# Moving three low-part subtractions of GpSimd in a decoder block with a mixture of experts

**Profile.** One profiled execution on the slowest core, in us unless ns is written; L12 is line 12 of the kernel. 1 busy time (PEld: TensorE's weight loads), 2 busy tenths in 40 slices (PEclk: granted clock), 3 DMA queues, 4 the chain that ended last, 5 costly groups with the idle time before them and its releaser, 6 DMA issues.

```text
span 57.4 us, 1288 instructions; the slowest of 8 cores (56.5 to 57.4 us)
## 1 busy us (share of the span) xinstructions
PE 51.6 (90%) x451; PEld 41.9 (73%) x451; DVE 43.8 (76%) x126; ACT 29.1 (51%) x74; POOL 26.3 (46%) x40
## 2 busy tenths in 40 slices
PE   4999799989999999989999999999199999999920
PEld 1333479669998955665685989998199999999910
DVE  1906749999994399998988597899999986753840
ACT  0462353299999999589796459134004214034000
POOL 4604395086969903399556539995062000000000
PEclk9999999999999999999999999999999999999998
DMA  0687799999998951000000000000000000000012
GB/s 0 159 224 142 216 292 239 279 273 315 309 311 283 384 224 38 0 0 6 0 11 0 0 0 0 0 0 11 0 0 0 0 0 0 0 0 0 0 34 58
DMA packets 1896, 5.46 MB, mean 95 GB/s; under 512 B 355, under 2 KB 995, under 8 KB 1763
## 3 DMA queue, kind: packets, MB, share of 16 engines
q1 hardware_dynamic: 1597, 5.11, 30.2%
q10 hardware_dynamic: 294, 0.28, 2.2%
HBM read 5.26 MB, written 0.13 MB: 94 GB/s over the span
## 4 chain that ended last, share of the span: by engine, by line
PE 58%; DVE 14%; POOL 6%; DMA 6%; ACT 6%; issue 5%; DVEq 0%; ACTq 0%; POOLq 0%
PE banks L826 13%; PE banks L910 11%; DMA x<-in_x 6%; PE banks L631 5%; PE banks L621 3%; POOL fold L431 3%; PE banks L726 2%; PE banks L708 2%; PE banks L736 2%; DVE gate L1187 2%; POOL rstd L394 2%; PE banks L614 2%; DVE x L1162 2%; POOL fold L433 2%; PE banks L673 2%
## 5 line engine op out<-in xcount | busy, mean ns | idle before, releaser
L571 ACT ACTIVATE silu<-banks 128x512 f32<-128x512 f32 x8 | 4.8, 595 | 12.9 <-PE banks L826 9.7
L910 PE MATMUL banks<-w,hid 128*128 128x128 f32 x72 | 9.5, 276 | 1.2 <-DVE hid L1146 1.2
L910 PEld LDWEIGHTS banks<-w,hid 128*128 128x128 f32 x72 | 8.7, 191 | 1.4 <-DVE hid L1146 1.4
L826 PE MATMUL banks<-x_hi,w_in_hi 128*128 128x256 f32 x32 | 9.4, 300 | 0.1
L408 POOL TENSOR_TENSOR w_in_lo<-w_in,w_in_hi 128x512 fp32r<-128x512 f32 x6 | 7.6, 1282 | 3.8 <-DVE weight L1208 2.6
L826 PE MATMUL banks<-x_hi,w_in_lo 128*128 128x256 f32 x32 | 8.8, 278 | 0.0
L826 PE MATMUL banks<-x_lo,w_in_hi 128*128 128x256 f32 x32 | 8.4, 278 | 0.0
L1146 DVE TENSOR_TENSOR hid<-banks,silu 128x512 f32<-128x512 f32 (+1 forms) x9 | 5.6, 628 | 3.4 <-ACT silu L571 3.4
L826 PEld LDWEIGHTS banks<-x_hi,w_in_hi 128*128 128x128 f32 x32 | 6.0, 189 | 0.2 <-issue 0.2
L826 PEld LDWEIGHTS banks<-x_hi,w_in_lo 128*128 128x128 f32 x32 | 6.1, 190 | 0.0
L826 PEld LDWEIGHTS banks<-x_lo,w_in_hi 128*128 128x128 f32 x32 | 5.8, 188 | 0.0
(11 more groups left out here) (167 smaller groups left out, 113.3 us busy)
## 6 DMA issues: line engine op xcount, KB each, us to landing
w_in<-in_w_in SPq DMA_DIRECT2D x3, 768.0 KB, 10.5
w<-in_w SPq DMA_DIRECT2D x1, 1152.0 KB, 15.4
outp<-in_outp SPq DMA_DIRECT2D x1, 704.0 KB, 6.0
cross<-in_cross SPq DMA_DIRECT2D x1, 288.0 KB, 6.4
kv<-in_kv SPq DMA_DIRECT2D x1, 256.0 KB, 4.5
wqkv<-in_wqkv ACTq DMA_DIRECT2D x1, 192.0 KB, 4.6
x<-in_x SPq DMA_DIRECT2D x1, 128.0 KB, 3.3
out<-x SPq DMA_DIRECT2D x2, 64.0 KB, 1.6
```

Source lines behind the costliest of these rows:

```text
L571: act.activation(silu[:, e % 2], h1_bank[e % 2].rearrange("q (f n) -> q f n", f=FCH), ACT.Silu).then_inc(silu_done, 1)
L826: return mm(dst[:, TOK * f:TOK * f + TOK], w[:, e, which, 128 * f:128 * f + 128], x_part[:, :], start=start, stop=stop, skip_group_check=True)
L910: m = mm(down_bank[e % 2][t], hid[:, e % 2, f, tile(t)], w2[:, e, f, :], start=(f == 0), stop=(f == FCH - 1), skip_group_check=True)
```

**Timings so far.**

| | before |
|---|---|
| median of 3 runs | 59.12 us (59.07 to 60.08) |
| profiled execution, its time | 59.07 us |
| profiled execution, its span on the slowest core | 57.4 us (all cores 56.5 to 57.4) |
| mean granted TensorE clock, all cores | 0.996 to 1.000 |
| TensorE busy | 51.6 us, 90% of the span |
| VectorE busy | 43.8 us, 76% |
| ScalarE busy | 29.1 us, 51% |
| GpSimd busy | 26.3 us, 46% |
| chain that ended last | PE 58%, DVE 14%, POOL 6%, DMA 6%, ACT 6%, issue 5% |

**Reference program.**

```python
x = x + L0_attn_ref(layernorm(x), ...)
x = x + L0_xattn_ref(layernorm(x), ctx, ctx, mask, Wq, Wk, Wv, Wo, bo)     # 16 heads, softmax over 64 keys
xf = layernorm(x).reshape(-1, 128)
gates = sigmoid(xf @ Wg)                                                    # 8 experts
vals, idx = top_k(gates, 2)
vals = vals / vals.sum(axis=-1, keepdims=True)
w = zeros((T, 8)).at[arange(T)[:, None], idx].add(vals)
shared = silu(xf @ Ws1) * (xf @ Ws3) @ Ws2
h = silu(einsum('td,edf->tef', xf, We1)) * einsum('td,edf->tef', xf, We3)   # FF = 256
x = x + (shared + einsum('tef,efd,te->td', h, We2, w)) / 3
```

**Modification.** GpSimd's low part of expert 2 goes between the two scales of the cross attention's queries, that of expert 3 takes the place of expert 2's (behind the softmax sums), and that of expert 4 waits for the seventh rank step. VectorE takes the maxima of piece 2 ahead of tile 1's variance, normalises tile 1 ahead of tile 0's low part, and fills the constant -0.5 in GpSimd's stead.

```diff
-LOW_EARLY, LOW_FOLDED, LOW_NORM, LOW_POOL = 2, 3, 5, 6
+LOW_EARLY, LOW_SCALED, LOW_WIDENED, LOW_RANKED, LOW_POOL = 2, 3, 4, 5, 6
+RANKED = 7
...
             pool.memset(zero[:, :], 0.0).then_inc(warm_ready, 1)
-            pool.memset(neg_half[:, :], -0.5).then_inc(half_ready, 1)
...
                 pool.tensor_tensor(q_scale[:, t:t + 1], var_eps[1][:, t:t + 1], neg_half[:, :], ALU.pow).then_inc(rstd_done[1], 1)
+                if t == 0:
+                    low_weights(range(LOW_EARLY, LOW_SCALED))
...
             pool.wait_ge(inv_widened, NT)
-            low_weights(range(LOW_EARLY, LOW_FOLDED))
+            low_weights(range(LOW_SCALED, LOW_WIDENED))
...
             pool.tensor_tensor(gate_e.ap(), euler[:, :].unsqueeze(2).broadcast_to([128, NT, EXPERTS]), neg_logit.ap(), ALU.pow).then_inc(gate_exp, 1)
-            low_weights(range(LOW_FOLDED, LOW_NORM))
+            pool.wait_ge(gate_step, RANKED)
+            low_weights(range(LOW_WIDENED, LOW_RANKED))
             pool.wait_ge(weight_ready, 1)
-            low_weights(range(LOW_NORM, LOW_POOL))
+            low_weights(range(LOW_RANKED, LOW_POOL))
...
             dve.memset(all_ones[:, :], 1.0).then_inc(ident_ready, 1)
+            dve.memset(neg_half[:, :], -0.5).then_inc(half_ready, 1)
...
             row_max(1)
+            row_max(2)
             norm_var(1, 1)
-            row_max(2)
             scale_var(1)
...
             normalise(0)
+            normalise(1)
             low_part(0)
-            normalise(1)
```

**Predicted.** The prediction took a VectorE chain to bound the kernel around the change, TensorE afterwards; closing TensorE's 1.24 us gap plus about 0.1 us of restart, less small costs, netted -1.3 us: 57.8 us, range 57.4 to 58.5.

**After the run.** Run time went down by 2.7%.

The changed kernel takes 57.57 us (median of 4 runs, 57.47 to 57.73); the kernel before took 59.28 us beside it (4 runs, 59.07 to 60.08). The ratio is 0.9726 (95% interval 0.9676 to 0.9776): faster by 1.3 to 1.9 us.

A forecast was written before the change was run, and what follows sets the result against it.

The forecast's parts named there:

- VectorE was held by GpSimd: Rank steps ahead of expert 2's `hid`: sum 1 + e (1.19 us) and first comparison (1.03 us) stretched by GpSimd's low parts.
- 1.75 us would be freed on VectorE: Rank steps: sum and comparison shrink by 1.0 + 0.75 us, so expert 2's `hid` starts near 38.9 instead of 40.66 us.
- only TensorE's wait of 1.24 us, with some 0.1 us for its restart, would be gained: TensorE before expert 2's second product: the whole 1.24 us gap closes, plus about 0.1 us; TensorE bounds the kernel afterwards.
- expert 4's low part, begun at the ranks, would end ahead of its first product: GpSimd, from about 39.0 us: ends near 40.3 us, before the first product, which moves from 42.31 to about 41.0 us.
- the way to the other side: Hold-up only moves: choice and weights stall 0.7 us, second tile's variance and folds 0.6 us; 59.3 us (within 2%: 0.31).
- expert 2's low part, put between GpSimd's two scales of the queries: Cross attention's queries: fits GpSimd's 1.43 us of idle time ahead of the second scale, perhaps costing 0.05 to 0.1 us.
- normalising tile 1 earlier: VectorE's normalisation of tile 1, done earlier, gives at most 0.2 us, swallowed by TensorE's gap.

**Why the prediction was right in its cause and off in three of its terms.**

- That VectorE was held by GpSimd, and that this kept TensorE waiting: right, and it is the main cause of the measured gain. The sum 1 + e and the first comparison, two rank steps ahead of `hid` of expert 2, took 1.19 and 1.03 us while two GpSimd subtractions ran beside them, and 0.17 and 0.29 us once these were moved. With one of the two subtractions put back the kernel lost 0.68 us, with both back it took 1.0024 of the time before (0.996 to 1.0088), and one spare subtraction whose result nobody reads held the sum for 1.21 us again.
- That 1.75 us would be freed on VectorE, and that only TensorE's wait of 1.24 us, with some 0.1 us for its restart, would be gained: right. `hid` of expert 2 starts 1.75 us after the sum 1 + e, where it was 3.51; TensorE no longer waits for it. Measured from the statistics of tile 0 in the cross attention, which lie ahead of all that the change acts on but the fill, the end comes 1.27 us earlier, against 1.3 forecast. That it comes so near is in part luck: at expert 4's first product the gain was 1.42 us, and some 0.15 us of it were lost again behind it.
- That expert 4's low part, begun at the ranks, would end ahead of its first product: right, 40.43 against 40.85 us. But the sum put its hold on VectorE at nothing, and this term failed: the hold-up that the prediction named as the way to the other side did come about, and this low part stretched the choice from 0.17 to 0.88 us. VectorE had room for most of it; `hid` of expert 3 came just too late, and expert 3's second product took 0.92 us up to the next product instead of 0.81. That it was room and not harmlessness shows where the sum is held too: with the spare subtraction the same stretched choice delayed that second product by a further 0.2 us.
- That expert 2's low part, put between GpSimd's two scales of the queries, would cost 0.05 to 0.1 us ahead of the second one: this step failed in its cause. With GpSimd's subtractions moved and VectorE's program left as it was, the scaling of tile 1's variance started as early as before (2.59 us behind the statistics) and the end came at 35.08 us, the best of all (36.44 before, 35.17 with the whole change). The cost there, 0.27 us at the variance and 0.13 us at the first normalisation, comes with VectorE's new order, which takes the maxima of piece 2 ahead of that variance: VectorE's part alone shows both.
- That normalising tile 1 earlier would give up to 0.2 us and be swallowed by TensorE's gap: no run shows such a gain, and with the gap gone nothing is there to swallow it. VectorE's part is 0.13 us behind at the first normalisation. At the end it is 0.15 us behind alone, and 0.09 us beside GpSimd's moves, so the new order of the two normalisations gave back 0.04 us at most.
- The time, 57.57 us against 57.8 forecast: the ratio of 0.9726 stands for 1.6 us, and some 0.35 us of these aren't found in the stretch that the change acts on. The two profiled executions, 59.07 and 57.73 us, differ by 1.34 us only, and the interval of the ratio goes down to 1.3 us. The start ahead of the stretch lasted 20.5 to 21.0 us by the medians of the kernels profiled here, without an order that follows the change. I take the rest for scatter of the start, which is not shown.

The Trainium skill, "SBUF — State Buffer", section "Who interferes with whom", says that VectorE and GpSimd share a pair of ports, taken as an exclusive lock for a whole instruction: by a VectorE instruction with two SBUF inputs against a GpSimd one that reads, and by a `tensor_scalar` in a two-port mode. The traces agree where GpSimd subtracted or filled: the comparison and the choice (two SBUF inputs) ended 0.13 and 0.03 us behind a subtraction and took 1.03 and 0.88 us instead of 0.29 and 0.17, and the sum (`tensor_scalar`) ended within 0.05 us of a subtraction's or a fill's end and took 1.2 and 1.1 us instead of 0.17. They do not agree for GpSimd's power for the gates, which reads two SBUF operands for 2.91 us: a VectorE subtraction with two SBUF inputs took its usual 0.28 us inside it (rows in the last section), and there the measurement decides. In which mode the sum ran, and that the ports are what holds VectorE, no run here shows.

**What to carry to other kernels.**

Where a small instruction takes several times what its twin of the same shape takes, look at what the neighbouring engine ran then, and whether both end together (within 0.13 us here); the price is not the small instruction but all that stands behind it in its engine's order. Move the neighbour's long instruction under work that isn't held (here maxima and products read from PSUM), and check what the new place holds in its turn: it costs nothing only as long as there is slack. Test each part of such a change alone, since here one part carried all of the gain and another cost 0.1 to 0.15 us.

**What the runs showed of the hardware.**

The hold depends on what VectorE does. Under subtractions of 1.3 us the aggregate of the variance took 0.17 us, the maxima from PSUM 0.66, the `hid` product (one operand in PSUM) 0.68: their usual times.

It also depends on what GpSimd does. Its power for the gates shows as busy for 2.91 us, on 128x16, and a VectorE subtraction with both operands in SBUF ran inside it unheld. GpSimd, then VectorE, after:

```profile
34.26 2.91 POOL L445 TENSOR_TENSOR gate_e<-euler,neg_logit 128x16 f32<-128x16 f32 x1
```

```profile
34.54 0.28 DVE L1100 TENSOR_TENSOR x_lo<-xnT,x_hi 128x128 fp32r<-128x128 f32 x1
```

So GpSimd being busy isn't enough to hold VectorE; why the power doesn't, no run here shows.

The change leaves one more such hold where it was. A VectorE copy of 128x128 (`inv_wide`) under one of GpSimd's folds (27.82 to 28.28 us after) takes 0.51 us, and its twin, which no GpSimd instruction overlaps, 0.23 us, before as after. What it costs the kernel wasn't tried. VectorE after:

```profile
27.85 0.51 DVE L1083 COPY inv_wide<-inv_sum 128x128 f32<-128x128 f32 x1
...
29.20 0.23 DVE L1083 COPY inv_wide<-inv_sum 128x128 f32<-128x128 f32 x1
```
